# Sums and turn of a gathered group moved to the head of TensorE's slot in two GNN layers

**Profile.** The page is one execution under the profiler, slowest core; times in us unless marked ns, Lnnn a source line. Parts: engine busy times, 40 slices in busy tenths (PEclk is TensorE's granted clock), DMA queues, the critical chain, the costliest instruction groups (busy, mean ns, idle before and its releaser), DMA issues. The chain is left out here.

```text
span 2823.7 us, 40805 instructions
## 1 busy us (share of the span) xinstructions
PE 2346.9 (83%) x12546; PEld 1897.8 (67%) x12546; DVE 1312.8 (46%) x3010; ACT 1184.0 (42%) x2316; POOL 1732.7 (61%) x1680
## 2 busy tenths in 40 slices
PE   2566887879898788999999988989997672799998
PEld 1344665656666676787887767877775472688887
DVE  5666666667776322222223212222222263476676
ACT  3233554555556343444443333433431151364553
POOL 3777776667777647776776556776777306144344
PEclk8578999999999899999998999999997665899999
DMA  6767999999999879998988878997977674233322
GB/s 210 237 182 230 325 310 299 295 301 334 318 310 340 297 263 332 321 325 307 333 305 281 282 253 282 310 315 266 310 250 204 196 234 142 85 120 95 107 94 45
DMA packets 297896, 708.99 MB, mean 251 GB/s; under 512 B 36035, under 2 KB 151820, under 8 KB 290009
## 3 DMA queue, kind: packets, MB, share of 16 engines
q0 software_dynamic: 123056, 394.64, 42.7%
q1 hardware_dynamic: 172458, 310.22, 31.9%
q10 hardware_dynamic: 2176, 1.63, 0.2%
HBM read 608.89 MB, written 95.15 MB: 249 GB/s over the span
## 5 line engine op out<-in xcount | busy, mean ns | idle before, releaser
L1027 POOL DMA_INDIRECT rows<-h_dram,idx_cols x1432 | 1486.6, 1038 | 644.1 <-issue 409.8
L1641 PE MATMUL bank<-a_late,h_late 128*128 128x512 f32 x2400 | 618.6, 407 | 21.8 <-issue 10.9
L1641 PEld LDWEIGHTS bank<-a_late,h_late 128*128 128x128 f32 x2400 | 452.1, 194 | 129.5 <-issue 32.9
L1538 PE MATMUL bank<-rows,onehot 128*128 128x256 f32 (+1 forms) x1432 | 411.5, 317 | 142.6 <-issue 103.8
L2061 DVE TENSOR_TENSOR agg<-agg,bank 128x256 f32 x358 | 148.9, 416 | 754.3 <-PE bank L1551 751.3
L1538 PEld LDWEIGHTS bank<-rows,onehot 128*128 128x128 f32 x1432 | 289.0, 202 | 166.7 <-issue 157.8
L1540 PE MATMUL bank<-rows,onehot 128*128 128x256 f32 x1432 | 381.9, 296 | 0.0
L1224 ACT COPY partial<-bank 128x256 f32<-128x256 f32 (+1 forms) x358 | 133.7, 374 | 590.5 <-PE bank L1540 590.4
L2045 DVE TENSOR_TENSOR onehot<-iota,rel_cols 128x512 fp32r<-128x512 f32 x358 | 245.7, 687 | 208.6 <-PE bank L1540 201.0
L1277 ACT CAST a_late<-a_late 128x1024 fp32r<-128x1024 uint8 x300 | 304.6, 1049 | 13.9 <-issue 7.5
L1540 PEld LDWEIGHTS bank<-rows,onehot 128*128 128x128 f32 x1432 | 291.7, 204 | 0.2
(11 more groups left out here) (262 smaller groups left out, 3068.9 us busy)
## 6 DMA issues: line engine op xcount, KB each, us to landing
h_late<-h_dram SPq DMA_DIRECT2D x60, 1280.0 KB, 8.1
h_first<-h_dram SPq DMA_DIRECT2D x100, 512.0 KB, 8.7
a_late<-a_dram SPq DMA_DIRECT2D x60, 640.0 KB, 7.6
h_dram<-row_out SPq DMA_DIRECT2D x48, 512.0 KB, 5.2
rows<-h_dram,idx_cols POOLq DMA_INDIRECT x1432, 5.0
a_dram<-stage SPq DMA_DIRECT2D x12, 1600.0 KB, 7.8
agg<-in_L_ffn_w_dram SPq DMA_DIRECT2D x16, 1024.0 KB, 5.2
a_first<-a_dram SPq DMA_DIRECT2D x100, 128.0 KB, 8.1
```

Source lines behind the costliest of these rows:

```text
L1027: pool.indirect_dma_start(row_slot(o)[:, c, 0:2 * D].bitcast(F32), None, h_dram[LAYER_OF[run]], bass.IndirectOffsetOnAxis(ap=idx_cols[:, c ...
L1538: pe.matmul(to[:, 0:width], onehot[:, o % 2, c, :], row_slot(o)[:, c, D:D + width], start=(c == 0), stop=False)
L1641: ins = pe.matmul(bank[per_half * m + w][:, :], h_of(run)[:, q, i, part * D + m * P:part * D + (m + 1) * P], a_of(run)[:, t % A_RING[run], ...
```

**Starting point.**

- time, median of 3 runs (lowest to highest): 2813.14 us (2808.35 to 2814.74)
- the profiled execution, its own time: 2825.4 us
- its span: 2823.7 us
- PE busy: 2346.9 us, 83%
- POOL busy: 1732.7 us, 61%
- DVE busy: 1312.8 us, 46%
- ACT busy: 1184.0 us, 42%
- granted TensorE clock, mean of the span: 0.9

**Computes.**

```python
def gin(h, Wa, ba, Wb, bb):
    agg = h + segment_sum(h[src], dst, num_segments=n)
    return relu(agg @ Wa + ba) @ Wb + bb

x = layernorm(x)
h = bn(relu(gin(x, W1a, b1a, W1b, b1b)), g1, be1)      # layer 1
h = bn(relu(gin(h, W2a, b2a, W2b, b2b)), g2, be2)      # layer 2
h = bn(relu(gin(h, W3a, b3a, W3b, b3b)), g3, be3)      # layer 3
x = x0 + h
x = x + ffn(layernorm(x))    # 8 experts, top 1, capacity 977 tokens, 256 -> 1024 -> 256, all f32
```

**Modification.** In layers 2 and 3 alone, TensorE's slot s now begins with the sums of group s and the turning of group s-1; the block's steps and the dense tiles follow. Before, the block's steps and the dense tiles came first, then the turning of group s-2, then the sums of group s. VectorE follows: in slot s it adds group s-1 to `agg` instead of group s-2, and an eviction in slot s waits for the additions up to the same group. ScalarE, GpSimd, the plan of the blocks and all buffers stay as they are.

```diff
@@ TensorE, fast_later(run)
                 for s in range(SLOTS_END[run]):
                     if s == C_ROW_AT:
                         sum_c(run)
+                    if s < slots_of(run):
+                        sum_rows(run, s)
+                    if 1 <= s < slots_of(run) + 1:
+                        turn_sums(run, s - 1)
                     mlp_steps(run, s)
                     for tile in tiles_in(run, s):
                         dense_tile(*tile)
-                    if 2 <= s < slots_of(run) + 2:
-                        turn_sums(run, s - 2)
-                    if s < slots_of(run):
-                        sum_rows(run, s)
@@ VectorE, fast_later(run)
                     for p in range(passes(run)):
                         if pass_end(run, p) == s:
-                            evict(run, p, group_no(run, s - 2))
+                            evict(run, p, group_no(run, s - 1))
                             evictions += 1
-                    if 2 <= s < slots_of(run) + 2:
-                        add_sums(run, s - 2, evictions)
+                    if 1 <= s < slots_of(run) + 1:
+                        add_sums(run, s - 1, evictions)
                     mlp_steps(run, s)
```

**After the run.** Change in run time: +1.1%.

The changed kernel takes 2839.73 us (median of 4 runs, 2835.84 to 2844.39) against 2810.74 us for the kernel before in the same runs. The ratio is 1.011 with a 95% interval of 1.0075 to 1.0145: about 1.1% slower. The profiled execution took 2842.68 us with a span of 2840.9 us.

The account below looks back on a forecast made before the run. It took TensorE to bound layer 2 and TensorE and GpSimd to nearly balance in layer 3; 30 + 10 + 3 - 9 - 5 = +29 us gave 2842 us, range 2806 to 2870 us.

Parts of the forecast that it names:

- TensorE sets the pace in layer 2: Layer 2: TensorE is busy all 50 us from 1250 to 1300 us at the full clock, while GpSimd's gathers leave gaps.
- A stall of about 1.2 us: TensorE's next sums: ScalarE's step, two casts and copy take some 3.2 us against one dense tile of 2.12 us.
- Stalls in layer 2, +30 us: TensorE waiting for ScalarE's copy in layer 2: 1.5 us per four slots, over some 80 slots, +30 us.
- Stalls in layer 3, 20 us with half of them hidden, +10 us: Layer 3, copy waits: 1 us per four slots, +20 us, half falling into slack beside GpSimd, so +10 us.
- A block's first product no longer waits: Layers 2 and 3, TensorE: the block's first product's wait for VectorE's row_out, 9.3 us in all, goes; about -9 us.
- Sums run a slot ahead of the dense tiles: Layers 2 and 3: gathers waiting for TensorE (67.8 us in all) start earlier where a heavy stretch ends; -5 us.
- Evictions ahead of the additions, +3 us: VectorE, layers 2 and 3: evictions now precede the addition that the next turning awaits; perhaps +3 us.

**Why the prediction was right.**

The main cause of the loss: with the sums at the head of TensorE's slot, the copy that frees their one bank stands, in ScalarE's unchanged program, behind a block's step and the casts of up to two dense tiles, and often one dense tile is all that TensorE has beside them. TensorE waited for that copy 56.9 us over layers 2 and 3, against 1.2 us before. In layer 2, where TensorE sets the pace, the layer grew by 21.9 us. With ScalarE's copy moved ahead of the block's step the changed kernel took 2802.33 us, ratio 0.9953 to the kernel before; with TensorE's old order and only the copy put late the kernel took 2855.39 us, ratio 1.0148. Between the changed kernel and the one with its copy ahead lie 37 us by the medians and about 44 us by the two ratios (1.011 and 0.9953): that is what the copy's place is worth. In the traces layer 2 has 32.9 us of it and layer 3 has 11.4 us.

Point by point:

- TensorE sets the pace in layer 2: held. It was busy 50 of 50 us from 1250 to 1300 us before and 48.68 us after, at the full granted clock, 1.00, in both. With the change made in layer 2 alone the kernel took 2840.87 us, ratio 1.0076, about 70% of the whole loss.
- A stall of about 1.2 us where one dense tile stands beside two casts, none where two dense tiles do: held; the timeline has 1.34 us in the one and none in the other. (The durations that were added up, 0.84, 1.99 and 0.38 us less the 2.12 us of a dense tile, give 1.1 us.) The step rests on ScalarE keeping its order: it stood idle for 3.77 us ahead of a block's step, and for the last 2 us or so of them the copy behind that step had its sums. The Trainium skill, PSUM — Partial Sum Buffer, section "Engine vs sequencer instructions", states that ScalarE's queue is strict first in, first out; this trace agrees, by those 2 us.
- Stalls in layer 2, +30 us: about right. The recorded waits there are 24.7 us in 40 times, 0.62 us each; with the copy moved ahead the layer was 32.9 us shorter than in the changed kernel.
- Stalls in layer 3, 20 us with half of them hidden, +10 us: the stalls are more, 32.3 us, and the part that costs is about as forecast. Of them 19.2 us lie behind 2100 us, nearly all after the layer's last dense tile, where nothing stands between the block's step and the sums and GpSimd issues its gathers back to back (40 from 2150 to 2200 us) while TensorE is busy 37.76 of 50 us. With the copy moved ahead of the casts alone these late waits stayed at 19.0 us, the other 13.1 us fell to 1.6 us, and the layer took 587.1 us; with the copy ahead of the block's step too, all went and it took 585.6 us, against 597.0 us in the changed kernel. So the late ones are as good as hidden, and the early ones cost about 10 us. These are single traces, and the same layer in the old order took 607.5 us in one and 592.7 us in another, so the 10 us are likely and not certain.
- A block's first product no longer waits until VectorE has taken an earlier block's rows (row_out) out of the bank, -9 us: held; 9.3 us before, no such wait in the changed kernel.
- Sums run a slot ahead of the dense tiles, so that gathers start earlier, -5 us: not seen by itself. With the copy moved ahead of the block's step layer 2 is 11.1 us shorter than before, which holds this term and the 9 us together, and GpSimd's wait for TensorE there is 45.0 us against 57.4 us. Layer 3 took 585.6 us in that run, less than in either trace of the old order. No run tells how much of this comes from the lead and how much from the copy's new place.
- Evictions ahead of the additions, +3 us: as recorded, the turning's wait for an addition rose from 2.5 to 8.1 us in both layers together, while the dense tile's wait for the eviction fell from 6.8 to 5.3 us: +4 us of waits.
- Not foreseen: GpSimd's gap between its last gather of layer 2 and its first of layer 3 is 34.3 us, against 29.6 us before; with the change in layer 2 alone it is 33.8 us, in layer 3 alone 29.6 us. In the new order more work stands behind a layer's last sums; that this makes the gap longer was not tried.

With the change in layer 3 alone the kernel took 2822.52 us, ratio 1.0015 (0.999 to 1.004), +4 us and not told from nothing: in that layer the cost of the late copy and the gains of the order nearly cancel, if the lengths above are typical.

So the mechanism was right and so were both sides of the sum: 40 us of stalls were forecast against 37 to 44 us measured, and -11 us for the rest (-9, -5 and +3) against -13 us by the ratio or -16 us by the medians with the copy ahead. That the totals meet at +29 us (2810.74 to 2839.73 us) is luck, as the interval leaves 21 to 41 us.

**What to carry to other kernels.**

Moving a step in one engine's program moves it against every other engine's program: for each value that the moved step waits for, look up where its producer stands in its own engine's order, and what that engine must finish first. A buffer that is freed by a copy wants the copy as the first thing that engine does after the data is there; here that turned a 1.1% loss into a 0.5% gain. A stall costs only where its engine sets the pace, so price it by stage: by the traces layer 3 with 19.0 us of these waits late in it, where GpSimd's gathers set the pace, was 1.5 us longer than without them, while layer 2 with 24.7 us of them was 32.9 us longer.

**What the hardware showed beside.**

The same layer 3 in the same order took 607.5 us in one profile and 592.7 us in another, a spread of 14.8 us, more than the +4 us that the change made there alone brought to the whole kernel; layer 2 in the same order agreed within 1.2 us (633.9 and 632.7 us). Layer 1, whose code is the same in all seven kernels, ended between 1007.30 and 1020.94 us in their traces. In the long layer 3 GpSimd waited for TensorE's sums 21.1 us, in the short one 9.6 us. From 1900 to 1950 us the long one shows TensorE at a granted clock of 0.86 and GpSimd busy 31.39 of 50 us:

```profile
1900.00:1950.00 50.00, 44.94 (x203) 35.54 (x203) 12.13 (x25) 16.12 (x27) 31.39 (x32) 0.86 0.75 253
```

and the short one, in the same stretch, though not the same point of its layer:

```profile
1900.00:1950.00 50.00, 42.84 (x223) 35.46 (x222) 14.97 (x30) 17.69 (x27) 37.89 (x39) 0.97 0.89 306
```

A stage's length in one profile is therefore not enough to call a difference of 10 us a gain. What sets off the slower stretch was not tried.
